# Reordering the first stage of a linear-attention and feed-forward layer on eight cores

**Profile.** One profiled execution on the slowest core, in us unless ns is written; L12 is line 12 of the kernel. 1 busy time (PEld: TensorE's weight loads), 2 busy tenths in 40 slices (PEclk: granted clock), 3 DMA queues, 4 the chain that ended last, 5 costly groups with the idle time before them and its releaser, 6 DMA issues.

```text
span 216.0 us, 3718 instructions; the slowest of 8 cores (211.4 to 216.0 us)
## 1 busy us (share of the span) xinstructions
PE 181.5 (84%) x1352; PEld 118.9 (55%) x1352; DVE 158.8 (74%) x364; ACT 130.3 (60%) x253; POOL 53.3 (25%) x65
## 2 busy tenths in 40 slices
PE   8858571989999999998959998777999959669992
PEld 8743330346544454577646556544798948426451
DVE  2668337476998259999999998999586956995045
ACT  2478179958589793978568576360889289500000
POOL 1041002129930442681877800000000000000000
PEclk9999997699999999999997999996799999979999
DMA  6999400500055658790171027402300000000005
GB/s 125 292 276 313 168 2 0 194 0 3 0 194 197 158 133 203 172 322 35 25 273 52 0 72 273 146 0 73 129 0 3 3 3 0 3 3 0 3 9 188
DMA packets 8582, 21.83 MB, mean 101 GB/s; under 512 B 1008, under 2 KB 4336, under 8 KB 7408
## 3 DMA queue, kind: packets, MB, share of 16 engines
q1 hardware_dynamic: 8560, 21.52, 32.0%
HBM read 17.32 MB, written 1.05 MB: 85 GB/s over the span
## 4 chain that ended last, share of the span: by engine, by line
DVE 37%; PE 25%; ACT 17%; issue 9%; POOL 6%; DMA 3%; SPq 1%; POOLq 0%; DVEq 0%; ACTq 0%
PE main L467 6%; DVE kvq_up L1068 5%; PE main L711 5%; DMA small<-small_in 3%; PE sc_ps L711 3%; DVE kd_region L1304 3%; ACT kvq_up L728 3%; ACT stacks L728 3%; PE main L560 2%; DVE low_max L1091 2%; PE sc_ps L560 2%; PE main L447 2%; ACT stacks L745 2%; DVE att_h L1134 2%; DVE att_h L1296 2%
## 5 line engine op out<-in xcount | busy, mean ns | idle before, releaser
L467 PE MATMUL main<-xto_region,kvq_up 128*128 128x512 f16 x84 | 18.4, 379 | 0.0
L560 PE MATMUL main<-pre_v,gate_region 128*128 128x256 f16 x88 | 14.1, 285 | 3.3 <-issue 2.3
L728 ACT ACTIVATE att_h<-kd_region 128x256 f16<-128x256 f32 x22 | 9.0, 411 | 10.7 <-DVE kd_region L1304 10.3
L745 ACT ACTIVATE kvq_up<-raw 128x512 bf16<-128x512 f32 (+2 forms) x14 | 11.2, 798 | 6.1 <-DMA raw<-w_k 6.1
L1068 DVE SCALAR_TENSOR_TENSOR kvq_up<-raw,w_scale,kvq_up 128x2048 f16<-128x2048 f32 (+2 forms) x7 | 11.6, 1681 | 3.7 <-ACT kvq_up L728 3.7
L1354 POOL TENSOR_TENSOR tmp<-kd_region,tmp 128x512 f16<-128x512 f32 x7 | 10.8, 1543 | 14.2 <-DVE xb L1021 8.4
L560 PE MATMUL main<-pre_v,kvq_up 128*128 128x256 f16 x88 | 14.1, 286 | 0.0
L560 PE MATMUL sc_ps<-pre_v,gate_region 128*128 128x256 f16 x88 | 14.1, 285 | 0.0
L711 PE MATMUL main<-stacks,att_h 128*128 128x512 f16 x44 | 11.7, 425 | 2.8 <-DVE att_h L1296 2.8
L560 PE MATMUL sc_ps<-pre_v,kvq_up 128*128 128x256 f16 x88 | 13.7, 279 | 0.0
L467 PEld LDWEIGHTS main<-xto_region,kvq_up 128*128 128x128 f16 x84 | 8.2, 99 | 9.4
(11 more groups left out here) (224 smaller groups left out, 462.9 us busy)
## 6 DMA issues: line engine op xcount, KB each, us to landing
raw<-w_gate SPq DMA_DIRECT2D x2, 1024.0 KB, 7.0
raw<-w_up SPq DMA_DIRECT2D x2, 1024.0 KB, 7.5
stacks<-tmp SPq DMA_DIRECT2D x12, 128.0 KB, 2.3
stacks<-gate_region SPq DMA_DIRECT2D x12, 128.0 KB, 2.3
xa<-x_pre SPq DMA_DIRECT2D x2, 512.0 KB, 7.5
raw<-w_v SPq DMA_DIRECT2D x2, 512.0 KB, 10.1
xb<-x_own SPq DMA_DIRECT2D x1, 1024.0 KB, 13.6
raw<-w_q SPq DMA_DIRECT2D x1, 1024.0 KB, 16.2
```

The lines of the kernel that those rows point to most:

```text
L467: last = nc.tensor.matmul(ps[:], weight(m, s, c)[:, g * P:(g + 1) * P], a[w][:, c, :], start=(c == 0 and n == 0), stop=(c == DC - 1 and n ...
L560: last = nc.tensor.matmul(ps[:, i * HALF:(i + 1) * HALF], weight(m, w, c)[:, cc * P:(cc + 1) * P], x2t[part][:, cc, tok], start=(part == 0 ...
L728: copy = lambda dst, src, **k: nc.scalar.activation(dst, src, ACT.Copy, **k)
L745: last = nc.scalar.activation(flat[p][1][:, cols].bitcast(BF16), raw_of(n)[:, cols], ACT.Square, accum_out=ss[:, g, col:col + 1], scale=un ...
```

**Old kernel.**

| what | value |
|---|---|
| time, median of 3 runs | 215.52 us (214.62 to 216.16) |
| the profiled execution's own time | 217.81 us |
| its span, slowest core (5); all cores | 216.0 us; 211.4 to 216.0 us |
| mean granted TensorE clock, die 0, die 1 | 0.958, 0.955 |
| busy: PE, DVE, ACT, POOL | 84%, 74%, 60%, 25% of the span |
| small input: size, from issue to landing | 21.0 KB, 7.3 us |

**Computes.**

```python
# x: (4, 1024, 512); 16 heads of 32; W_qkvu: (2048, 512); gate, up: (1408, 512); down: (512, 1408)
def attention(x):
    q, k, v, u = split(x @ W_qkvu.T, 4)
    q, k = silu(heads(q)), silu(heads(k)); v = heads(v)
    for i in blocks_of_64:            # kv is carried from block to block
        out[i] = (q[i] * q_decay) @ kv + ((q[i] @ k[i].T) * diag_decay) @ v[i]
        kv = exp(-64 * s) * kv + (k[i] * k_decay).T @ v[i]
    o = out * rsqrt(mean(out * out) + 1e-6)
    return (u * o) @ W_out.T
x = x + attention(layernorm(x))
h = layernorm(x)
x = x + ((silu(h @ gate.T * gate_s) * (h @ up.T * up_s)) @ down.T) * down_s
```

**Modification.** The small input is loaded by ScalarE's own DMA queue, first of all. Twelve of the sixteen decay heads go ahead of the squares of w_k, four between the squares of w_v. x_pre's tiles 2 and 3 are transposed one after the other, ahead of both of their k products. `silu_kp(0)` and `silu_kp(1)` go ahead of the high parts of w_v. `chunk_decay` goes later and gets a semaphore of its own. VectorE norms tiles 2 and 3 ahead of the low parts of x_pre tile 1 and w_k, norms x_own without a v low part between, and takes u's powers later; the squares and norms of w_u go later too.

```diff
@@ sync
-            sp.dma_start(small[:], small_in).then_inc(small_loaded, 16)
@@ tensor
             normed_transposes("xp", xa, 2, xn_ready, 3)
-            token_major("kp", xtp, 2, "k", (x_hi, freed["xp"]), lambda: norms("v"))
             normed_transposes("xp", xa, 3, xn_ready, 4)
+            norms("v")
+            token_major("kp", xtp, 2, "k", (x_hi, freed["xp"]))
             token_major("kp", xtp, 3, "k", (x_hi, freed["xp"]))
...
             norms("q")
-            norms("u")
...
             token_major("vp", xtp, 3, "v")
+            norms("u")
@@ scalar
+            act.dma_start(small[:], small_in).then_inc(small_loaded, 16)
+            act.wait_ge(small_loaded, 16)
+            act.wait_ge(setup_ready, 1)
+            decay_heads(range(H - 4))
             square("k", ["k0", "k1"])
-            act.wait_ge(small_loaded, 16)
             act.wait_ge(own_grids, 2)
             for n in range(NT):
-                nc.scalar.activation(k_decay[:, n, :], slope_tok, ACT.Exp, scale=setup[:, C_NEGDIST + n:C_NEGDIST + n + 1])
-            nc.scalar.activation(chunk_decay[:], slope_feat, ACT.Exp, scale=-float(C)).then_inc(tables_ready, 1)
+                last = nc.scalar.activation(k_decay[:, n, :], slope_tok, ACT.Exp, scale=setup[:, C_NEGDIST + n:C_NEGDIST + n + 1])
+            last.then_inc(tables_ready, 1)
             square("k", ["k2"])
...
             square("v", ["v0"])
+            decay_heads(range(H - 4, H)).then_inc(decay_ready, 1)
             square("v", ["v1"])
-            act.wait_ge(setup_ready, 1)
-            decay_heads(range(H // 2))
-            x_high("xp", xtp, 2, x_hi, X_UP, bank_of["xp", 2])
-            x_high("xp", xtp, 3, x_hi, X_UP, bank_of["xp", 3])
-            decay_heads(range(H // 2, H)).then_inc(decay_ready, 1)
+            nc.scalar.activation(chunk_decay[:], slope_feat, ACT.Exp, scale=-float(C)).then_inc(chunk_ready, 1)
             for g in range(HG):
                 last = nc.scalar.activation(q_decay[:, g, :], setup[:, C_NEGPOS:C_NEGPOS + C], ACT.Exp, scale=slope_feat[:, g:g + 1])
             last.then_inc(q_table_ready, 1)
-            high("v0")
-            high("v1")
+            x_high("xp", xtp, 2, x_hi, X_UP, bank_of["xp", 2])
+            x_high("xp", xtp, 3, x_hi, X_UP, bank_of["xp", 3])
             act.wait_ge(*low_done("k0"))
             act.wait_ge(k_decay_ready, 1)
             silu_kp(0)
             silu_kp(1)
+            high("v0")
+            high("v1")
             silu_kp(2)
             kd_high(0)
             kd_high(1)
             square("q")
             silu_kp(3)
-            square("u")
+            x_high("xo", xto, 0, x_hi, X_UP, bank_of["xo", 0])
+            x_high("xo", xto, 1, x_hi, X_UP, bank_of["xo", 1])
             v_high("vp", v_pre, 0, 0)
             v_high("vp", v_pre, 1, 1)
-            x_high("xo", xto, 0, x_hi, X_UP, bank_of["xo", 0])
-            x_high("xo", xto, 1, x_hi, X_UP, bank_of["xo", 1])
+            square("u")
             v_high("vp", v_pre, 2, 2)
@@ vector
-            x_low("xp", xtp, 1, x_hi, 1, X_UP, bank_of["xp", 1])
-            low("k1")
-            low("k2")
-            in_turn(layer_norm(xa, xa, 2, 2, xn_ready, True), key_scales())
+            def second_tile_and_lows():
+                x_low("xp", xtp, 1, x_hi, 1, X_UP, bank_of["xp", 1])
+                low("k1")
+                low("k2")
+            in_turn(layer_norm(xa, xa, 2, 2, xn_ready, True, second_tile_and_lows), key_scales())
+            x_low("xp", xtp, 2, x_hi, 2, X_UP, bank_of["xp", 2])
             in_turn(powers("v"))
-            x_low("xp", xtp, 2, x_hi, 2, X_UP, bank_of["xp", 2])
...
-            in_turn(layer_norm(xb, xb, 0, NT, xn_ready, True, lambda: v_low("vp", v_pre, 0, 0)))
-            v_low("vp", v_pre, 1, 1)
+            in_turn(layer_norm(xb, xb, 0, NT, xn_ready, True))
             x_low("xo", xto, 0, x_hi, 4, X_UP, bank_of["xo", 0])
             x_low("xo", xto, 1, x_hi, 5, X_UP, bank_of["xo", 1])
+            v_low("vp", v_pre, 0, 0)
+            v_low("vp", v_pre, 1, 1)
             in_turn(powers("q"))
             known(ts(SC_Q, pw_of("q"), XW_DOWN, None, ALU.mult))
-            in_turn(powers("u"))
             v_low("vp", v_pre, 2, 2)
             x_low("xo", xto, 2, x_hi, 6, X_UP, bank_of["xo", 2])
             x_low("xo", xto, 3, x_hi, 7, X_UP, bank_of["xo", 3])
             low("q")
+            in_turn(powers("u"))
             v_low("vp", v_pre, 3, 3)
@@ gpsimd, state_decay(0)
                     pool.wait_ge(state_ready, 1)
+                    pool.wait_ge(chunk_ready, 1)
```

More of the change, by code:

```diff
@@ L267, in build_program @@
         kd_done, kd_hi, kd_lo, v_hi = sem("kd_done"), sem("kd_hi"), sem("kd_lo"), sem("v_hi")
-        own_grids = sem("own_grids")
+        own_grids, chunk_ready = sem("own_grids"), sem("chunk_ready")
         k_hi, k_lo, q_hi, q_lo = sem("k_hi"), sem("k_lo"), sem("q_hi"), sem("q_lo")
```

**After the run.** Faster: a run takes 4.5% less time than it did.

| | before | after |
|---|---|---|
| time, median | 215.84 us (214.62 to 216.49, 4 runs) | 206.13 us (205.17 to 207.34, 4 runs) |
| ratio to before, 95% interval | | 0.9545, 0.9508 to 0.9582 |
| spans of the eight cores | 211.4 to 216.0 us | 200.0 to 203.4 us |
| mean granted TensorE clock, die 0, die 1 | 0.958, 0.955 | 0.973, 0.972 |
| small input, issue to landing | 7.3 us | 3.7 us |

A forecast was written before the change was run, and what follows sets the result against it. Hand-overs between engines were taken to bound the kernel ahead of 60 us. Gains of 9.6 us plus some 1.3 of smaller waits and slow clock, less about 1.7 given back, net 9.2: 206.3 us, 203.0 to 210.0 in 8 of 10.

The forecast's parts named there:

- the tables ahead of it: On ScalarE ahead of k's first silu: sixteen decay heads and the q table; the last eight heads alone take 2.43 us.
- TensorE's own waits: Waits of 1.80 and 0.78 us ahead of the third and fourth k products, to close by transposing x_pre's tiles 2 and 3 together.
- The prediction's 27.5 us: Forecast start of v's product on TensorE, instead of 37.1 us, with silu 0 near 24 us instead of 35.75.
- its own sum: Gain on the path: 5.36 us ahead of v's product, 1.68 for the clock, 1.80 and 0.78 at k products; 9.6 us.
- The prediction's way to the other side: Small input lands no earlier, at 10.3 us; twelve heads hold everything back by 4.4 us; 217 us; slower given 0.03.
- The 3 us of gain that it left to the later stages: If the small input lands late, the later stages were to keep only 3 us of the gain.
- 1.68 us for the fallen clock: At v's product, eight TensorE matmuls took 3.57 us where eight like them took 1.89; the 1.68 us was to come back.
- 1.7 us at v's last low part: Given back: TensorE waits for v's last low part, behind q's low part of 3.02 us and u's powers, about 1 us.

**Why the prediction held, and where it was off.**

The prediction was 206.3 us (203 to 210); 206.13 us was measured.

- **The bound.** It said that hand-overs bind the first stage, the largest being v's product, which waited 5.36 us for k's first silu. That held, and the main cause of the 9.7 us is that ScalarE finishes earlier what v's product and the norm of x_own wait for: k's first two silus and the two high parts of w_v. The last of the four ends 16.7 us behind the start of w_k's norm instead of 24.9 us, and the first silu starts at 25.2 instead of 35.8 us. v's product starts at 28.75 instead of 37.1 us with no idle time ahead of it, and the stretch from w_k's norm to the state's last product, which was 45.7 to 46.3 us, is 36.2 us. The rest of the kernel took as long as before (155.6 and 155.3 us on core 3).
- **What made the silu late.** The prediction named the tables ahead of it. That is one part. With heads and q table put back alone the kernel took 210.0 us: the silu came 3.5 us later within the stretch, the stretch was 3.5 us longer, and on cores 3 and 5 another 1.4 us came ahead of the stretch from a table load that the edit displaced. The second part it named only for TensorE's own waits. With the transposes of x_pre's tile 3 put back behind the k product of tile 2, and nothing else, the kernel took 209.5 us, and silu and stretch were again 3.5 us later and longer, because the high part of tile 3 stands ahead of the silus and ScalarE stood until it could run. In the kernel before this is the 5.38 us wait at 28.26 us:

```profile
28.26 0.60 ACT L728 ACTIVATE pre_v<-main 128x512 f16<-128x512 f32 x1 [5.38 <-PE main L408]
28.75 2.43 ACT L820 ACTIVATE att_h<-gate_region,small 128x128 f32<-128x128 f32 x8
```

- **Where v's product starts.** The prediction's 27.5 us does not fit its own sum. The waits it closes ahead of v's product, 5.36, 1.80 and 0.78 us, are 7.9 us, and 37.1 less 7.9 is 29.2 us. Measured were 28.75 us, 8.1 us earlier within the stretch, so the sum of the three waits was about right.
- **The early input.** Twelve heads in ScalarE's idle time needed the slopes early. The prediction's way to the other side gave 4.4 us as the price of a late input and 217 us as the time. With the small load back on SyncE's queue behind w_k, w_k's norm came 5.7 us later than in the kernel after (5.0 to 5.7 us later than in the kernel before), and the kernel took 212.5 us, 6.4 more than the kernel after but 3.4 less than the kernel before. The 4.4 us was too little by the prediction's own rows: heads that start at 10.3 us end at 13.9 us, 5.7 us behind the 8.16 us at which the squares had started. TensorE's clock fell behind the longer wait besides. The 3 us of gain that it left to the later stages were too few: the stretch stayed 9.1 us shorter than before.
- **The silus ahead of v's high parts.** The prediction set this beside the heads. Put back alone it made the silu 3.5 us later too, but cost only 0.3 us of the stretch: the high parts of w_v were then done first, the last of the four pieces only 1.4 us later, and TensorE was busy with the k products until shortly before. So the start of the silu, by which the prediction counted, is not by itself what sets the time. The time measured, 207.75 us, is 1.6 over that of the full change, but its interval (0.954 to 0.967) overlaps (0.951 to 0.958).
- **The step that failed: 1.68 us for the fallen clock as a term of its own.** With the gap ahead of v's product in the kernel before filled by 22 idle matmuls and all else as before, the clock stayed up and v's product ended 2.1 us earlier. The norm of x_own, for which TensorE waits next, came at most 0.6 us earlier, since VectorE takes v's first low part inside that norm, and v's first high part stood behind ScalarE's square of w_u. The kernel took 219.6 us, 1.3% more than before, with the clock falling in or behind the next wait on six of eight cores. The kernel with heads and q table put back says the same within one run: two cores lost the clock at v's product and four kept it, and the stretch is 39.7 us on all six. So the 1.68 us could come back only together with an earlier chain on ScalarE, which the change brought; of that, the reordered end of the stage carried 0.6 us, and 1.8 to 2.0 us on two cores that lost the clock without it.
- **What was given back.** Forecast 1.7 us at v's last low part, measured a wait of 1.17 us. Not forecast: a wait of 1.68 us within k's first product, as VectorE's chain for the norm of tiles 2 and 3 now goes ahead of the low part of tile 1 that TensorE needs. Together 2.9 us of new waits, where 1.7 were forecast. That the total still came out to 0.2 us is in part luck: the terms were not independent, and their errors cancelled.

The parts were undone one at a time, each from the full change. How much any of them would bring alone on the kernel before was not tried, and VectorE's new order for x_pre was not undone alone.

**What to carry to other kernels.**

In an engine with a fixed order, look for the wait in front of the late instruction before the work in front of it: here one high part that waited 5.4 us for another engine held two silus that had long been possible. Count a slow-clock stretch as gain only after asking which other chain ends at the same time; two chains that ended 0.1 us apart made 2.1 us worth nothing. Work that depends on one small input goes into the idle time of the first weight load only if that input is issued first.

**What the hardware showed that was not expected.**

A VectorE instruction on 128x2 values took 1.27 us instead of 0.17, and ended with GpSimd's subtraction. VectorE and GpSimd, kernel after (core 3):

```profile
15.55 1.27 DVE L1018 TENSOR_SCALAR ln_y<-mv 128x2 f32<-128x2 f32 x1
```
```profile
14.67 2.12 POOL L1361 TENSOR_TENSOR kvq_up<-att_h,kvq_up 128x1024 f16<-128x1024 f32 x1
```

It ended at 16.82 us, GpSimd's at 16.79. In the kernel before (core 5) another one, on 128x4 values at 37.76 us, took 0.90 us and ended at 38.66, while GpSimd's ended at 38.63; the like instruction in the kernel after took 0.17 us. The Trainium skill's page "SBUF — State Buffer", section "Who interferes with whom", says that the port pair which VectorE and GpSimd share is an exclusive lock and not a shared bandwidth; the trace agrees for these two, which are held to the end of the other instruction and not merely slowed. Not every VectorE instruction is held: at 15.27 and 15.43 us, during the same instruction of GpSimd, one took 0.25 us for two and one on 128x1 values 0.12 us. Here the hold delayed the norm chain by 1.1 us, by the trace a part of the new 1.68 us wait.

TensorE's clock did not follow the idle time alone. It fell behind 5.36 us of idle time in the kernel before, on all eight cores: from 37.1 to 42.8 us its mean was 0.62 of the full 2.4 GHz on core 5, where the kernel after has 1.00 for the same product. With the tables put back it fell at v's product behind 2.25 us on cores 3 and 5 (3.58 us for eight matmuls on core 3), and behind the same wait it stayed up there on cores 0, 1, 2 and 7. With the end of the stage put back it stayed up behind 2.24 us on core 5 and fell in or behind such a wait on cores 6 and 7. In the kernel with 22 idle matmuls it stayed up on two of eight cores behind 2.98 us.

The switch from Exp to Silu costs what its load lasts: the load starts at 23.94 us and the silu at 25.23 us. The Trainium skill's page "ScalarE: Activation LUTs", section "What ACT_TABLE_LOAD costs", has 1283 ns for the load, which this trace confirms with 1.28 us, and some 1380 ns of drain beside it; here the engine's whole loss is 1.3 us. Where the load falls matters more: ahead of the first wait it is free, behind the wait for w_k it put 1.3 us on the path.
